# One bank of scores moved ahead of the first transposes, and gather and root moved ahead of the second scatter

**Trace summary.** One profiled execution on the slowest core, in us unless ns is written; L12 is line 12 of the kernel. 1 busy time (PEld: TensorE's weight loads), 2 busy tenths in 40 slices (PEclk: granted clock), 3 DMA queues, 4 the chain that ended last, 5 costly groups with the idle time before them and its releaser, 6 DMA issues.

```text
span 347.5 us, 8733 instructions
## 1 busy us (share of the span) xinstructions
PE 326.1 (94%) x2558; PEld 311.2 (90%) x2558; DVE 288.4 (83%) x905; ACT 223.9 (64%) x529; POOL 199.2 (57%) x188
## 2 busy tenths in 40 slices
PE   7999899999999999999889999999999999999940
PEld 4888799999999999998789999999999999999940
DVE  4764558888888988989599999999999999899970
ACT  4673544444444447886848788788788788878800
POOL 2183103322222256875688887888887787776541
PEclk9999999999999999999999999999999999999995
DMA  8999974343331256765557767676676676677121
GB/s 258 328 351 349 414 291 148 127 125 125 121 121 50 70 181 156 225 202 156 152 169 173 226 204 169 197 239 166 188 249 167 168 251 183 160 229 201 19 31 15
DMA packets 31812, 63.89 MB, mean 184 GB/s; under 512 B 3566, under 2 KB 21948, under 8 KB 31660
## 3 DMA queue, kind: packets, MB, share of 16 engines
q1 hardware_dynamic: 24300, 54.90, 47.2%
q0 software_dynamic: 6416, 7.66, 12.8%
q10 hardware_dynamic: 1072, 1.05, 1.0%
HBM read 55.72 MB, written 7.88 MB: 183 GB/s over the span
## 4 chain that ended last, share of the span: by engine, by line
PE 74%; DMA 8%; DVE 7%; issue 5%; POOL 2%; ACT 1%; POOLq 1%; DVEq 1%; SPq 0%
PE psum L678 24%; PE psum L687 20%; PE psum L557 11%; PE psum L577 10%; DMA out<-y_out,slot_row 5%; PE psum L569 3%; PE psum L530 2%; DMA router<-router_w 2%; DMA slots<-ent,slot_i 2%; PE psum L664 1%; PE psum L516 1%; DVE pT_lo L880 1%; POOL slots L1409 1%; DVE h_lo_even L1091 1%; DVE xf_now L944 1%
## 5 line engine op out<-in xcount | busy, mean ns | idle before, releaser
L678 PE MATMUL psum<-xT_slot,w_now 128*128 128x128 f32 x928 | 108.5, 275 | 0.0
L678 PEld LDWEIGHTS psum<-xT_slot,w_now 128*128 128x128 f32 x928 | 106.1, 192 | 0.0
L1439 POOL DMA_INDIRECT out<-y_out,slot_row x29 | 63.4, 2185 | 19.6 <-DVE y_out L1074 7.5
L1409 POOL DMA_INDIRECT slots<-ent,slot_i x22 | 24.7, 1124 | 47.8 <-DVE ent L956 43.4
L1401 POOL TENSOR_TENSOR rstd<-var,minus_half 128x1 f32<-128x1 f32 x40 | 31.2, 780 | 28.1 <-DMA slots<-table_init 13.2
L1267 ACT ACTIVATE w_hi_even<-w_sb 128x2048 fp32r x15 | 28.7, 1913 | 19.7 <-PE psum L687 19.6
L687 PE MATMUL psum<-w_hi_even,h_hi_even 128*128 128x256 f32 x120 | 35.1, 293 | 2.9 <-DVE h_lo_even L1091 2.9
L1082 DVE TENSOR_TENSOR w_lo_even<-w_sb,w_hi_even 128x1024 fp32r<-128x1024 f32 x30 | 36.6, 1219 | 0.1
L1267 ACT ACTIVATE w_hi_odd<-w_sb 128x2048 fp32r x14 | 26.8, 1912 | 15.1 <-PE psum L687 14.9
L1430 POOL TENSOR_TENSOR xb_slot<-x_slot,norm_sb 128x256 f32<-128x256 f32 x29 | 31.4, 1084 | 8.7 <-PE psum L664 7.8
L1309 ACT ACTIVATE hT_even<-psum,b1T 128x128 f32<-128x128 f32 x120 | 34.1, 366 | 1.0 <-PE psum L678 0.5
(11 more groups left out here) (184 smaller groups left out, 826.3 us busy)
## 6 DMA issues: line engine op xcount, KB each, us to landing
w_now<-w SPq DMA_DIRECT2D x29, 1024.0 KB, 5.1
w_sb<-w SPq DMA_DIRECT2D x8, 1024.0 KB, 12.0
adj_sb<-adj SPq DMA_DIRECT2D x10, 677.0 KB, 4.4
norm_sb<-norm_rows SPq DMA_DIRECT2D x1, 3072.0 KB, 16.2
out<-x_res SPq DMA_DIRECT2D x11, 128.0 KB
xf_rows<-xf_now SPq DMA_DIRECT2D x11, 128.0 KB
xf_early<-xf_now SPq DMA_DIRECT2D x7, 128.0 KB, 1.8
x_res<-x SPq DMA_DIRECT2D x3, 256.0 KB, 5.3
```

The costliest lines, as they stand in the source:

```text
L678: m = pe.matmul(psum[:, 2 * u + b, f * P:(f + 1) * P], w1_now[:, u, c, at:at + P], xT_slot[:, u, c, :], start=(c == 0), stop=(c == DC - 1))
L1409: pool.indirect_dma_start(slots, bass.IndirectOffsetOnAxis(ap=slot_i[0:rows, t, k:k + 1], axis=0), ent[0:rows, t, k, :], None).then_inc(sl ...
L1439: pool.indirect_dma_start(out, bass.IndirectOffsetOnAxis(ap=slot_row[:, i:i + 1], axis=0), y_out[:, u], None, compute_op=ALU.add).then_inc ...
```

**Timings so far.**

| what | value |
|---|---|
| time, median of 3 runs | 348.22 us (347.52 to 351.0) |
| profiled execution, its own time | 349.3 us |
| its span in the profile | 347.5 us |
| TensorE matmul busy | 326.1 us, 94% |
| VectorE busy | 288.4 us, 83% |
| ScalarE busy | 223.9 us, 64% |
| GpSimd busy | 199.2 us, 57% |
| granted TensorE clock, mean | 0.986 |

**Computes.**

```python
xn = layernorm(x)
q, k, v = xn @ Wq.T + bq, xn @ Wk.T + bk, xn @ Wv.T + bv
a = q @ k.T * (1 / 16) + adj + adj
x = x + softmax(a) @ v
xf = layernorm(x)
gate_vals, idx = top_k(xf @ router_w, 2)
gates = softmax(gate_vals)
for e in range(8):
    h = relu(xf @ w1[e] + b1[e]) @ w2[e] + b2[e]
    y = layernorm(xf + h) * gamma[e] + beta[e]
    out = out + sum(where(idx == e, gates, 0)) * y
return x + out
```

**Patch.** On TensorE, `scores` can now do a range of its banks. Bank 0 of tile 1 is issued directly behind the last query batch, ahead of the waits for v and qT and of the first tile's transposes; banks 1 and 2 stay behind the transposes.

On GpSimd, at the seam, `gather(6)` and the root of tile 2 come ahead of the scatter of tile 1. The former `step(4, 0)` (root 2, bias 5, gather 7, scatter 2) is written out around it.

```diff
--- before.py
+++ after.py
@@ -546,9 +546,9 @@
                     queries(t // CHUNKS_PER_BANK)
 
 
-            def scores(t, with_table=False):
+            def scores(t, with_table=False, b0=0, b1=SB):
                 pe.wait_ge(q_ready, t + 1)
-                for b, (k0, kn) in enumerate(KEY_BANKS):
+                for b, (k0, kn) in list(enumerate(KEY_BANKS))[b0:b1]:
                     if with_table and b == SB - 1:
                         pe.wait_ge(rank_taken, t - 2)
                         turn_table(0)
@@ -595,10 +595,11 @@
             values(T - 2)
             values(T - 1)
             queries(len(Q_BATCHES) - 1)
+            scores(1, b1=1)
             pe.wait_ge(v_ready, T)
             pe.wait_ge(qT_ready, len(Q_BATCHES))
             turn_probs(0)
-            scores(1)
+            scores(1, b0=1)
             weigh_high(0)
             weigh_low(0)
             turn_probs(1)
@@ -1479,11 +1480,14 @@
             add_rows(0, 0, True)
             rsqrt(1, y_moments, y_rstd)
             add_bias(4, 0)
-            add_rows(1, 1)
             pool.wait_ge(xf_stored, 16 * (T + 1))
             pool.wait_ge(slots_ready, 2)
             gather(6, 0, xf_dram)
-            step(4, 0)
+            rsqrt(2, y_moments, y_rstd)
+            add_rows(1, 1)
+            add_bias(5, 1)
+            gather(7, 1, xf_dram)
+            add_rows(2, 0)
             step(5, 1)
             assert EARLY == 6
             for i in range(6, SLOT_TILES - 3):
```

**Forecast.** TensorE, busy for 94% of the span, was taken to bound the kernel at both places. 1.3 us from the attention bank plus 2.5 us at the seam gave 3.8 us off 348.22, so 344.4 us, range 342.9 to 347.0.

**Outcome.** The edit cost 2.9% of the run time.

The kernel after takes 358.12 us (357.36 to 359.11, 4 runs) against 347.87 us, a ratio of 1.029 (95% interval 1.025 to 1.033). Of 21 later runs of the unchanged kernel four took 357.2 to 360.8 us and one 353.3 us, and one of four of the kernel with only the seam changed took 349.5 us, so a program now and then lands at the other time without any change to it; the ratios leave these five runs of before out.

A forecast was written before the change was run, and what follows sets the result against it.

The forecast's parts named there:

- The step that failed: Expert loop behind the seam: one chain of TensorE, which should carry the whole 3.8 us gain to the end.
- The rival: Expert loop: earlier gather shares DMA engines with first scatter, TensorE loses 0.3 us in 23 steps, about 351 us; slower 0.04.
- The attention bank: First scores bank of tile 1, moved before the transposes, fills TensorE's 1.34 us wait for qT; about 1.3 us stays.
- The claim that the exponentials come in time: Attention: VectorE reaches the shortened scores late anyway, yet exponentials are ready for the next transposes, so about 1.3 us stays.
- The seam: Gather 6 and root in GpSimd's 5.11 us idle time bring TensorE forward 3.1 us; 2.5 us stay after a 0.6 us wait.
- The mechanism: At the seam, the root's end at 171.51 releases VectorE, though the row names the scatter; root would end near 167.2.
- the 0.6 us that layer 2 of tile 5 was to wait: Behind the seam: the next root stands behind the third scatter, so this layer waits 0.6 us, subtracted from 3.1 us.

**Why the prediction was wrong.**

The forecast was 344.4 us, 1.1% faster; measured were 358.1 us, 2.9% slower, in all four runs.

**Main cause: scatters in step with the weight loads.** The expert loop has two rhythms. In one, as in the profiled execution of before, the scatter-add of a tile is issued some 2 us or more away from the nearest 1 MB load of w1 and lands in 4.5 us; TensorE sets the step, 6.65 us. In the other, which the changed kernel falls into, scatter and load are issued within 0.8 us of each other, the scatter lands in 6.2 us, the next one can go out only 0.76 us later, and the step is 6.98 us. GpSimd's next root stands behind the scatter, so VectorE and then TensorE get late, and TensorE's layer 1 releases the next load: the load is late by as much as the scatter, and the two stay together: in the changed kernel's loop every scatter is issued between 0.2 us behind and 0.8 us ahead of a load. Over 21 steps this is 7.0 us; 3.7 us more came at the end, where layer 2 of the last tile waited 2.97 us for h_lo (timeline of TensorE after):

```profile
339.31 0.35 PE L688 MATMUL psum<-w_hi_even,h_hi_even 128*128 128x256 f32 x1 [2.97 <-DVE h_lo_even L1092]
```

The runs show it from both sides. With half of each w1 load left out and nothing else altered, the changed kernel took 347.4 us with 4.5 us landings. With each load held back by one layer 2 it took 349.1 us: the landings were then 5.7 us, and with the 0.76 us that is still less than TensorE's 6.65. With one pause of 3.4 us on TensorE it took 351.7 us instead of 358.1, fast steps from the pause on. The kernel before, with GpSimd held up once for 3.9 us, took 355.9 us, slow steps from there on. With the seam reordered alone three of four runs took 359.4 to 360.5 us and one 349.5 us; with the bank of scores moved alone it was 347.4 us.

That scatter and load share engines is what the page "DMA: Bandwidth & Descriptors" of the Trainium skill states, section "Issuing engines are not separate DMA queues": DMAs from any engine run on the same 16 DMA engines and interleave. The runs agree: 6.2 us beside the full load, 4.5 with the load halved or elsewhere.

**The step that failed.** The prediction said that the loop behind the seam is one chain of TensorE and would carry the gain to the end; that the landing of the scatters could become the chain was put at nothing in its sum. Behind this lay an assumption that it did not state: that each scatter would land in 4 to 5 us, as in the trace of before. But it had itself brought TensorE forward and the third scatter with it: layer 1 of tile 5 ended, the load of w1 that this releases (for tile 7) went out at 171.83, and the scatter of tile 2 followed at 172.46, landing after 6.67 us. The next scatter waited 2.17 us and met the next load. That GpSimd's order in the loop puts the root behind a scatter that waits was counted once, as 0.6 us, and not as a loop that can feed itself.

**The rival.** The strongest way to the other side was that GpSimd falls behind by one scatter and TensorE loses some 0.3 us in each later step, giving about 351 us. This happened: 0.33 us a step. Its trigger was another (the load of w1, not the earlier gather: with the w1 loads halved and the gather as early, the slower loop stayed away), the end of 3.7 us was not in it, it started from a gain that was too large, and it was held for much too unlikely, with 4% for slower.

**The attention bank, forecast 1.3 us.** The hole was filled (1.40 us for 1.34), but at most about 0.5 us stayed. The claim that the exponentials come in time held for the tile itself and failed one tile later, where VectorE waited 2.17 us for the adjacency rows. They set that line's start before too (0.03 to 0.04 us behind their landing), just in time for TensorE, so what TensorE gained was mostly spent waiting. That it is this load rests on the program (no other wait is left) and on its landing at 51.23 us, just ahead of the line at 51.27, not on a run that moves the load. Between executions the first scatter's issue varies by more than the gain (157.6 to 159.0 us with the bank moved, 158.4 to 159.3 without).

**The seam, forecast 2.5 us net.** It gave 1.8 in this pair of traces. The mechanism held: the root, not the scatter that the row names, released VectorE, and gather and root fit into the idle time. Of TensorE's two waits the one for the gather went (0.87 us) and the one for h_lo shrank from 2.18 to 1.45 us, as the root (0.58 us taken, 1.35 measured, start 166.27) and h_lo (0.69 taken, 1.76 measured) were taken too short; the 0.6 us that layer 2 of tile 5 was to wait didn't come.

The gain was also read from one long execution. In it the first scatter took 7.84 us to land, and the way from its issue to the turn of tile 7 took 23.4 us. In the unchanged kernel that had GpSimd delayed later on, that scatter landed in 6.26 us and the same way took 21.5 us, as short as in the five traces with the new order (21.6 us each, whatever the landing). So in such an execution the new order saves nothing there, and the forecast subtracted from a median of 348.2 us a wait that not every execution has.

**What to carry to other kernels.**

In a loop of several engines, a transfer's landing time is not a constant of the kernel: it depends on what is in flight beside it, and a move of a few microseconds ahead of the loop can change it for all steps. Before moving work at the entry of such a loop, compare each chain's round (here landing + issue + what follows) with the step that the busiest engine sets: here 6.96 against 6.65 us meant that the loop could lock, 5.26 that it recovers. To find out whether a slower loop is a property of the program or of its phase, pause one engine once and see whether the steps after it differ. And before a wait is subtracted from a median, see in more than one trace whether it's there each time: here the landing that it hung on took 6.3 us in one execution and 7.8 in another.

**What the runs showed of the hardware that was not expected.**

The landing of a scatter-add of 128 rows of 1 KB by when the 1 MB load of w1 is issued, from the expert loops of the profiled executions with full loads:

| load issued, from the scatter's issue | landing |
|---|---|
| no load nearby (the last tiles) | 3.6 to 4.7 us |
| 2.7 to 3.6 us behind | 3.7 to 4.7 us |
| 1.6 us behind (one case) | 4.3 us |
| 1.1 to 1.3 us behind (two cases) | 6.8 and 7.2 us |
| 0.1 us ahead to 0.9 us behind | 5.5 to 6.7 us |
| 0.2 to 0.7 us ahead | 5.1 to 5.6 us |
| 1.0 to 1.5 us ahead | 4.6 to 5.2 us |
| 1.9 to 3.2 us ahead | 4.1 to 4.6 us |

"Behind" means that the load goes out after the scatter. At the seam the offset is not all: a scatter issued 0.6 to 0.7 us behind its load took 6.0 to 6.7 us there, and those 1.0 to 1.9 us behind, with gathers beside them, 4.7 to 8.3 us.

GpSimd and VectorE were slower where they met. VectorE's h_lo, which reads two SBUF tensors, took 1.76 us instead of 0.69 when GpSimd's addition was under way, and ended 0.56 us after it; in the slower rhythm the one-column root on GpSimd took 1.7 us on the mean instead of 0.81, and in 16 of 20 steps it ended 0.41 to 0.43 us after VectorE's subtraction for w2_lo. The page "SBUF — State Buffer" of the Trainium skill, section "Who interferes with whom", says that a VectorE instruction with two SBUF inputs contends with a GpSimd instruction that reads SBUF, and that the order of issue decides which of the two blocks. The two pairs of durations agree with it. In the faster rhythm the root's row runs 0.5 us into that subtraction, which still takes its usual 1.22 us, so no row there shows GpSimd holding VectorE up.

One program can have two stable times 10 us apart, and the kernel before has them as well: one delay of 3.9 us on GpSimd, through which the chain of the loop did not run, cost it 8 us. Untouched, it took 357.2 to 360.8 us in four of 21 runs; none of these has a trace, so that they are the same slower loop is likely and not shown.
